# Products with unread results in TensorE's gaps ahead of the pipelined loop of an attention kernel

## What was changed

A helper is added that multiplies the identity with 256 columns of the input `y` and leaves the result in PSUM, where nothing reads it. It is called for four products after the second `turn_xn`, four after the last `fill`, and in the first frame two after `S02+`, two after `S01+`, one and four around the `XT` items after `S00+`, and five after `S13+`: 22 products in all. Nothing else differs; VectorE's separate order for the last frame (`DVE_OVER`) is in both kernels.

```diff
-PE_EXTRA = {"first": placed("S00+: XT2 XT3", "Q12: XD0"), "over": placed("Y1-: GT0 GT1 GL0 GT2 GL1")}
+PE_EXTRA = {"first": placed("S02+: UO2", "S01+: UO2", "S00+: UO1 XT2 XT3 UR4", "S13+: UR5", "Q12: XD0"), "over": placed("Y1-: GT0 GT1 GL0 GT2 GL1")}
...
+            def unread(count, out_bank):
+                for _ in range(count):
+                    nc.tensor.matmul(out_bank, ident[:, :], y[:, 0:2, :].rearrange("p t d -> p (t d)"), start=True,
+                                     stop=True)
+
...
+                elif item[0] == "UO":
+                    unread(item[2], o_ps[:, 0:256])
+                elif item[0] == "UR":
+                    unread(item[2], ring_ps[:, 1, 0:256])
...
             turn_xn(1, s_ps[:, 0, 512:1024], False)
+            pe.wait_ge(load_x[0], 16)
+            unread(4, o_ps[:, 0:256])
             pe.wait_ge(xn_split, 2)
             for x in sorted(range(2, 4), key=lambda x: J_RANK[x,]):
                 fill(x)
+            unread(4, o_ps[:, 0:256])
             pe.wait_ge(load_gate, 16)
```

## The computation

```python
b, t, d = x.shape                                  # 2, 1024, 128
qkv = jnp.einsum('btd,ed->bte', layernorm(x), qkv_w)
q, k, v = (to_heads(u) for u in jnp.split(qkv, 3, axis=-1))      # 16 heads of 64
q = q * cos + rotate_half(q) * sin
k = k * cos + rotate_half(k) * sin
scores = jnp.einsum('bhqd,bhkd->bhqk', q, k) * DH ** -0.5
attn = jax.nn.softmax(jnp.where(causal, scores, -jnp.inf), axis=-1)
out = jnp.einsum('bhqk,bhkd->bhqd', attn, v)
x = x + jnp.einsum('bte,de->btd', out.transpose(0, 2, 1, 3).reshape(b, t, H * DH), out_w)
x = x + moe(layernorm(x))      # an expert over its capacity is dropped whole
```

## Where the time went without the edit

| what | before |
|---|---|
| median of 3 runs | 537.7 us (535.96 to 537.76) |
| the profiled execution | 537.92 us, span 536.1 us |
| TensorE (PE) busy | 490.8 us, 92% of the span |
| VectorE busy | 425.1 us, 79% |
| ScalarE busy | 315.8 us, 59% |
| GpSimd busy | 252.3 us, 47% |
| PE's share of the chain that ended last | 86% |
| mean granted clock of TensorE | 0.964 |

### Profiler output for the unedited kernel

One profiled execution on the slowest core, in us unless ns is written; L12 is line 12 of the kernel. 1 busy time (PEld: TensorE's weight loads), 2 busy tenths in 40 slices (PEclk: granted clock), 3 DMA queues, 4 the chain that ended last, 5 costly groups with the idle time before them and its releaser, 6 DMA issues.

```text
span 536.1 us, 12621 instructions
## 1 busy us (share of the span) xinstructions
PE 490.8 (92%) x4066; PEld 340.3 (63%) x4066; DVE 425.1 (79%) x1367; ACT 315.8 (59%) x736; POOL 252.3 (47%) x149
## 2 busy tenths in 40 slices
PE   1668899999999999999999999999999999998682
PEld 0325566667676766766676767767666667665561
DVE  5859496979787888979697978788796969787757
ACT  1346665848395766657584848566665858384310
POOL 2605545381909272553629090826356371900445
PEclk9769999999999999999999999999999999999885
DMA  6103526171626253452618161624435160705120
GB/s 189 79 0 123 115 97 136 72 166 45 167 62 160 45 151 79 125 115 81 149 41 194 44 163 31 177 60 135 95 110 129 78 152 39 184 10 111 39 79 0
DMA packets 25928, 53.97 MB, mean 101 GB/s; under 512 B 5936, under 2 KB 13360, under 8 KB 25904
## 3 DMA queue, kind: packets, MB, share of 16 engines
q1 hardware_dynamic: 25040, 52.45, 37.8%
q10 hardware_dynamic: 864, 1.22, 0.7%
HBM read 4.36 MB, written 1.05 MB: 10 GB/s over the span
## 4 chain that ended last, share of the span: by engine, by line
PE 86%; DVE 6%; issue 4%; POOL 1%; ACT 1%; DMA 1%; POOLq 0%; DVEq 0%; ACTq 0%
PE s_ps L1008 25%; PE ring_ps L1021 14%; PE o_ps L1053 14%; PE o_ps L1035 10%; PE ring_ps L990 6%; PE ring_ps L1069 6%; PE ring_ps L981 3%; PE ring_ps L983 3%; PE ring_ps L982 3%; DVE by_block L804 1%; PE s_ps L942 1%; DVE pt L799 1%; PE s_ps L936 1%; DMA y<-in_x 1%; DVE y L819 1%
## 5 line engine op out<-in xcount | busy, mean ns | idle before, releaser
L791 DVE CUSTOM_DVE_ANT_0 p_head<-s_ps,mask 128x512 f32<-128x512 f32 (+7 forms) x256 | 186.5, 754 | 29.3 <-issue 29.2
L641 ACT ACTIVATE p_head<-p_head,neg_max 128x512 f32<-128x512 f32 (+7 forms) x256 | 195.4, 766 | 22.5 <-DVE neg_max L791 22.5
L543 POOL TENSOR_TENSOR qk<-qk,cos_s 128x1024 f32<-128x1024 f32 x30 | 71.1, 2371 | 217.3 <-DMA qk_swap<-qk 217.3
L1008 PE MATMUL s_ps<-qk_r 64*128 64x512 f32 (+3 forms) x768 | 159.1, 526 | 9.5 <-DVE neg_max L791 7.5
L1008 PEld LDWEIGHTS s_ps<-qk_r 64*128 64x128 f32 x768 | 66.7, 190 | 68.0 <-issue 58.5
L1021 PE MATMUL ring_ps<-ident,p_head 128*128 128x128 f32 x672 | 95.0, 278 | 4.7 <-DVE y L819 2.4
L653 ACT ACTIVATE o_t<-o_ps 128x512 f32<-128x512 f32 x32 | 19.1, 597 | 124.6 <-PE o_ps L1053 124.6
L1021 PEld LDWEIGHTS ring_ps<-ident,p_head 128*128 128x128 f32 x672 | 75.4, 141 | 26.5 <-issue 11.7
L819 DVE SCALAR_TENSOR_TENSOR y<-ring_ps,inv_sum,y 128x128 f32<-128x128 f32 x256 | 70.5, 344 | 17.4 <-PE ring_ps L1069 15.8
L799 DVE COPY pt<-ring_ps 128x512 f32<-128x512 f32 (+2 forms) x112 | 63.7, 602 | 20.4 <-PE ring_ps L1021 20.3
L1053 PE MATMUL o_ps<-pt,v 128*64 128x256 f32 (+3 forms) x640 | 79.5, 395 | 0.0
(11 more groups left out here) (92 smaller groups left out, 376.8 us busy)
## 6 DMA issues: line engine op xcount, KB each, us to landing
regrouped<-by_block SPq DMA_DIRECT2D x256, 120.0 KB, 2.3
qk_swap<-qk SPq DMA_DIRECT2D x64, 256.0 KB, 2.4
y<-in_x SPq DMA_DIRECT2D x4, 256.0 KB, 7.4
w_qk<-in_qkv_wT SPq DMA_DIRECT2D x8, 128.0 KB, 2.1
out_y<-y SPq DMA_DIRECT2D x1, 1024.0 KB, 6.0
cos_s<-in_cos ACTq DMA_DIRECT2D x1, 512.0 KB, 4.4
sin_s<-in_sin ACTq DMA_DIRECT2D x1, 512.0 KB, 6.1
w_v<-in_qkv_wT SPq DMA_DIRECT2D x8, 64.0 KB, 1.9
```

What stands on the lines that cost most here:

```text
L543: pool.tensor_tensor(dst[:, hf, :, :], dst[:, hf, :, :], rotary(tab, hf), ALU.mult).then_inc(rope_part, 1)
L641: nc.scalar.activation(rows, rows, ACT.Exp, scale=-1.0, bias=neg_max[:, n:n + 1], accum_out=row_sum[:, b % 2, c, h, j:j + 1]).then_inc(pro ...
L791: nc.vector.tensor_tensor_reduce(probs[c][h][:, p_off(c, j):p_off(c, j) + w], s_bank(c, j, h)[:, 0:w], mask[:, 8 * P - w:8 * P], -1.0, 3.4 ...
L1008: mm = nc.tensor.matmul(s_bank(c, j, h)[:, 512 * hf:512 * hf + width], qk_r[rows, b % 2, c, 0, j * P:(j + 1) * P], qk_r[rows, b % 2, hf, 1 ...
```

## A guess before measuring

Ahead of the loop over heads, a relay between TensorE and VectorE, slowed by a low clock, was taken as the bound; 5.2 us saved less a possible 0.6 us overrun, net about 4.5 us, gave 533.3 us, 8 in 10 between 531.0 and 537.0.

## Timing with the edit

Change in run time: -0.72%.

With the change the kernel takes 532.76 us (median of 6 runs, 532.46 to 534.07), without it 536.72 us (6 runs, 535.43 to 537.76). The ratio is 0.9928, with a 95% interval of 0.9906 to 0.995: 0.7% faster. The profiled execution of after took 532.78 us, span 531.0 us. That of before, 537.92 us, is above all six of its runs, so what is read from the pair of profiles may be a little more than the usual gain.

The account below looks back on a forecast made before the run.

Parts of the forecast that it names:

- Main cause: Ahead of the loop over heads: 22 added products in TensorE's waits hold the clock up, so the relay saves 5.2 us.
- the relay: Ahead of the loop over heads: TensorE's scores, VectorE's maxima, then the next scores into the same PSUM bound the kernel.
- The gain kept to the end: From 60 us on TensorE is busy 9.44 us of 10, so the net gain of about 4.5 us stays.
- The sum: Ahead of the loop: 5.2 us saved in the relay, possible overrun of 0.6 us, net about 4.5 us.
- until the first maxima: First scores, a 3.36 us burst at half clock: the relay saves about 1.1 us up to the first maxima.
- at the next scores: Scores following the first maxima: the relay saves 0.5 us if the clock holds.
- at tile 13: Eight score records at 31.34 us, 3.78 us long at the low clock: 2.0 us saved.
- at tile 12: Eight score records at 37.71 us, 3.18 us long at the low clock: 1.6 us saved.
- The loss of 0.6 us: The four added products ahead of the scores at 31.34 us may overrun their wait by 0.6 us.
- The price of a product: Each added product of 256 columns: 0.43 us at full clock, 0.85 us at half; 9.5 us in all, nearly all in waits.
- The slower end: Clock falls despite the products; groups of four and five overrun by 1.4 to 1.7 us each: 542 us; over 0.5% slower 0.08.
- The predicted time: Whole kernel: 533.3 us, 8 times in 10 between 531.0 and 537.0 us; faster by over 0.5% 0.74.

## Looking back

### Why the prediction was right, and where its terms were off

**Main cause: confirmed.** The change makes the kernel 4.0 us faster (536.72 to 532.76 us; 3.7 us are seen ahead of the loop in the two profiles) because the added products hold TensorE at full clock from the last projections ahead of the loop (19 us) on, so that the scores which VectorE waits for take about half the time. The three large bursts of scores (the first one, that of tile 13 and that of tile 12, `S13` and `S12` of the written order) take 1.77, 1.99 and 1.77 us in place of 3.36, 3.78 and 3.18 us; the granted clock, which had been 0.50 at 32 to 36 us, reads 1.00. With the same 22 products cut to 8 columns the bursts were at 3.36 and 3.79 us again and the kernel took 538.58 us, no faster than before (ratio 1.0019, interval 0.9997 to 1.0041). The Trainium skill, "TensorE: Matmul & The Clock Gate", section "What's actually happening", says that "the default state is throttled, and activity releases the throttle". The traces agree: the kernel's first projections, at 13 to 16 us, are 0.43 us apart, at half speed, and the full speed, 0.23 us apart, is first seen behind them.

**Reading the relay as the limit: right.** I had said that scores and maxima wait for each other ahead of the loop, so that faster scores count in full. The first maxima came 0.90 us earlier, those of tile 1 1.32 us, of tile 13 2.32 us, of tile 12 3.73 us.

**The gain kept to the end: right.** Over the loop TensorE is busy nearly all the time, and the stretch from the first to the last value projection lasted 441.0 us before and 440.9 us after. GpSimd's rotation started 3.5 us earlier (42.62 in place of 46.15 us). Behind the loop the two profiles differ by another 1.3 us, where the change touches nothing, and over eight profiles that stretch ranged from 44.0 to 45.8 us: of the 5.1 us between the two spans only 3.7 are shown to be the change's.

**The sum: 5.2 us saved, 0.6 us lost, about 4.5 us net; the traces have 4.5 saved, 0.8 lost, 3.7 net.** Term by term: until the first maxima 1.1 us forecast and 0.90 measured; at the next scores 0.5 and 0.42; at tile 13 2.0 and 1.8; at tile 12 1.6 and 1.4. Each was a little large, 0.7 us together. The first term was also misdescribed: 1.1 us isn't half of the 3.36 us burst (1.7 us) but half of the 2.3 us from the burst's start at 22.28 us to the first maxima at 24.58 us.

**The loss of 0.6 us: the step that failed.** I had allowed for the four products ahead of tile 13 overrunning their wait. In the profile of the change they didn't: TensorE still stood idle for 0.26 us behind them. A loss of 0.8 us, for which the sum had no term, came at that place from elsewhere. VectorE's product with the sines, of two operands in SBUF, now began at 26.69 us, while GpSimd was still normalizing (its pass ran from 25.73 to 27.63 us), and took 2.02 us in place of 1.22. Its end follows GpSimd's, not its own start: in the five profiles in which it began before GpSimd's pass was over, between 26.49 and 27.07 us, it took 1.59 to 2.23 us and ended 1.08 us after that pass each time. In the other three it began with GpSimd done, at 28.01 to 29.34 us, and took 1.22 us. The Trainium skill, "SBUF — State Buffer", section "Who interferes with whom", says that a VectorE instruction with two SBUF inputs contends with a GpSimd instruction that reads SBUF, as the second input comes through an interface that both use; the durations agree. A faster TensorE had moved VectorE into GpSimd's way; no run took GpSimd's pass away, so this rests on the timing of the eight profiles. Without this loss the overrun might well have come: in the second profile of the kernel with only the 14 products in the first frame, VectorE was done in time, the burst of tile 13 started without any idle time, and I estimate it 0.5 us late (32.69 us, where the maxima before it ended at 32.17 us and other bursts start 0.05 us behind them). By this estimate the two losses stand in place of each other and don't add up.

**The price of a product: right where the clock was known, low for the first group.** I had 0.43 us each: two took 1.13 us and five 2.42 us with the end of the last one. At half clock I had 0.85 us: two took 1.75 us in one profile of the kernel with only the 14 products in the first frame. The first four took 2.59 us and not 1.7, because the clock was still low when they began, and the fill behind them began 0.12 us later than before. In one execution of the kernel without the last five products, the same up to there, the clock rose later still and the fill began at 19.32 us, 0.7 us late. The slower end that I had named, the clock falling in spite of them, didn't show in the profile of the change.

**The predicted time**, 533.3 us, is 0.5 us over the median. It was counted from a median of 537.7 us for the kernel before, which over six runs is 536.72 us; the 3.7 us that the traces show up to the loop, taken off that, give 533.0 us. The gain forecast too large and the start taken too high nearly cancel, so part of the closeness is luck.

**Which of the products matter.** With the eight ahead alone the kernel took 535.96 us (ratio 0.9995); with the 14 in the first frame alone 534.06 us (0.9951); with all 532.76 us (0.9928). The intervals of the last two overlap (0.993 to 0.9972 and 0.9906 to 0.995), so it is shown that the eight ahead alone are not enough, and not that they are needed. A gap left open can let the clock fall for the burst behind it: without the five products in the last gap that burst took 1.77 us in one profile and 2.69 us in another.

### What to carry to other kernels

Where TensorE works in short bursts between waits for another engine, look at the granted clock and at the time of one burst there against the same burst in the dense part. If it is about twice as long and the burst is on the chain, products with unread results in the waits can pay, provided that they end before the wait does (price one at both clocks) and that they are real work (256 columns did it here, 8 didn't). Fill the other gaps in the row too: an open one let the clock fall in one of two profiles here. Then look at what the faster engine sets off elsewhere: 0.8 of 4.5 us was lost here because VectorE's instruction moved into GpSimd's.

### What the runs showed of the hardware

**The clock's changes aren't tied to the program.** Two executions with the same instructions up to 22 us had the fill's products 0.23 us and 0.43 us apart at the same place, and the first scores at 3.36 and 1.77 us; the same gap of 2.58 us was survived once and not the other time; and the first four added products, with the same instructions ahead of them, took 2.00, 2.25, 2.59 and 3.18 us in four profiles, as the clock rose at another moment in each. The Trainium skill, "TensorE: Matmul & The Clock Gate", section "What's actually happening", says as much: what watches the activity is free-running and isn't reset when a kernel starts. So one profile of such a stretch can mislead: the kernel with the 14 products ranged from 532.46 to 535.87 us, and only the second of its two profiles had the pattern that its median suggests. The end of the kernel, which the change doesn't touch, has such a spread too: its last 60 records of products with the values took 4.62 us in the profile before and 3.50 us after.

**The clock's column reads 1.00 up to its first fall, whatever the speed.** In the kernel whose 22 products had 8 columns each it reads 1.00 all the way to 41 us, though half speed is plain from the bursts (3.36 and 3.79 us), and so it does in before at 12 to 16 us, where the products are 0.43 us apart, as at 1.2 GHz. The stretch of the kernel with 8 columns in which tile 13's burst took 3.79 us reads thus (us, busy and instructions of TensorE, PEclk, DMA share, GB/s):

```profile
36.00:37.00 1.00, 1.00 (x6) 1.00 0.00 0
37.00:38.00 1.00, 1.00 (x4) 1.00 0.00 0
```

So the clock is to be read together with the distance of equal products: 512 columns of the split projections are 0.23 us apart at full and 0.43 us at half clock. Its mean, 0.977 in that kernel against 0.964 in the one before, doesn't tell which of the two ran its bursts faster.
